# The second layer of the first expert mixture in split operands, and the first cross attention in another order

### What is the reference?

```python
# first cross attention, x is normalised first
scores = where(mask == 0, -inf, (x@Wq.T + bq) @ (ctx@Wk.T + bk).T / sqrt(128))
x = x + (softmax(scores) @ (ctx@Wv.T + bv)) @ Wo.T + bo
# first mixture, dense: every expert sees every token; wdense holds the two weights of a token
h   = gelu(xn @ w1[e] + b1[e])                 # 128 -> 512
moe = sum_e wdense[:, e] * (h @ w2[e] + b2[e]) # 512 -> 128
nonabel = moe @ expm(gens[0]) @ expm(gens[1]) @ expm(gens[2])
x = x + xn_in + abel*(1-g) + nonabel*g         # g a sigmoid of both
```

### What does the change do?

The second layer of the mixture is put in split operands as well, and turned: w2 is now the stationary operand, features lie on the output's partitions, and 512 tokens are the columns. Hidden values and w2 are split into high and low parts: GpSimd rounds the hidden values and splits w2, VectorE makes the low hidden part. The weight of a token now varies along a row, so the weights go out to DRAM and come back broadcast, one row set per expert; VectorE multiplies and adds in two operations of 512 columns. The turned sum needs no transposes behind the loop, and they go.

In the first attention the exponentials' work, the output weights and the bias of scores leave their places: squares and output weights follow the first scores, the Horner steps lie at the last tile and in the next stage, the queries' product with the key bias goes to VectorE, and masks are made tile by tile. The generators load from the SP queue and two bias columns from the ACT queue.

```diff
+        hidden_high = [[rounded_in("r1", 4 * TOKENS)[:, c * TOKENS:(c + 1) * TOKENS] for c in range(4)],
+                       [rounded_in(name, TOKENS) for name in ("qT", "kT", "res", "hT")]]
+        hidden_low = [rounded_in(name, 4 * TOKENS)[:, :].rearrange("p (c n) -> p c n", c=4) for name in ("r3", "r4")]
+        w2_high = [rounded_in(name, DF)[:, :].rearrange("p (c d) -> p c d", c=4) for name in ("w_a", "w_bT")]
+        w2_low = rounded_in("w2", 2 * DF)[:, :].rearrange("p (s c d) -> p s c d", s=2, c=4)
...
+            def load_token_rows(e):
+                sp.dma_start(token_rows[e % 2], token_weights[e:e + 1, :].broadcast_to([P, TOKENS])).then_inc(sem(f"d_rows_loaded{e % 2}"), 16)
...
+            sp.wait_ge(sem("d_w_tokenT"), GROUPS)
+            sp.dma_start(token_weights, w_tokenT).then_inc(sem("d_weights_stored"), 16)
+            sp.wait_ge(sem("d_weights_stored"), 16)
+            for e in range(2):
+                load_token_rows(e)
...
-            expm_add(2, 1)
-            make_mask(0)
-            expm_add(1, 2)
-            expm_add(0, 3)
-            add_q_bk(0)
-            make_mask(1)
-            add_q_bk(1)
-            pool_add_row(gp, "b", 0, bo_row, ("b_w", 2))
-            for t in range(2, TILES):
+            for t in range(TILES):
                 make_mask(t)
                 add_q_bk(t)
-                if t == 3:
-                    pool_add_row(gp, "b", 1, bo_row, ("b_w", 2))
+                if t == 2 or t == 5:
+                    pool_add_row(gp, "b", t // TPG, bo_row, ("b_w", 2))
+            for k in range(3):
+                expm_add(2 - k, k + 1)
...
+            def round_hidden(e, slot):
+
+                for n in range(8):
+                    c, g = n // GROUPS, n % GROUPS
+                    wait_alone(gp, "d_gelu", 8 * e + (n + 1))
+                    nc.gpsimd.tensor_copy(d_hidden(slot, 0, c, g).bitcast(fp32r), hidden(slot)[:, c, g * GW:(g + 1) * GW]).then_inc(sem("d_high"), 1)
+
+            def split_w2(e, slot):
+
+                wait_alone(gp, f"d_w2_loaded{slot}", 8 * (e - slot) + 16)
+                nc.gpsimd.tensor_copy(w2_part(slot, 0).bitcast(fp32r), w2[:, slot, :, :]).then_inc(sem("d_w2_split"), 1)
+                gp.wait_ge(sem("d_w2_split"), 2 * e + 1)
+                nc.gpsimd.tensor_tensor(w2_part(slot, 1).bitcast(fp32r), w2[:, slot, :, :], w2_part(slot, 0), ALU.subtract).then_inc(sem("d_w2_split"), 1)
+
+            def pool_expert(e, slot, more):
+                round_hidden(e, slot)
+                split_w2(e, slot)
+                if more:
+                    pool_split_w1(gp, "d", e + 2, slot)
+
+            pool_expert(0, 0, True)
             for g in range(GROUPS):
 
                 gp.wait_ge(*nth("d_normed", g + 1))
                 nc.gpsimd.tensor_tensor(gx(x, g), gx(x, g), gx(res, g), ALU.add).then_inc(sem("d_x_res"), 1)
-            for g in range(GROUPS):
-
-                gp.wait_ge(*nth("d_x_res", g + 1))
+            gp.wait_ge(*nth("d_x_res", GROUPS))
+            gp.wait_ge(sem("d_abel_p"), GROUPS)
+            pool_expert(1, 1, True)
+            for g in range(GROUPS):
+
                 gp.wait_ge(sem("d_abel"), g + 1)
                 nc.gpsimd.tensor_tensor(gx(x, g), gx(x, g), gx(abel, g), ALU.add).then_inc(sem("d_x_abel"), 1)
-            pool_split_other_w1(gp, "d")
+            with gp.Fori(1, NE // 2 - 1) as pair_of_experts:
+                for slot in range(2):
+                    pool_expert(2 * pair_of_experts + slot, slot, True)
+            for slot in range(2):
+                pool_expert(NE - 2 + slot, slot, False)
...
+            def pe_output_weights():
+                pe.wait_ge(sem("w_a_loaded"), 16 * 3)
+                for i_ in (2, 3):
+                    i = nc.tensor.transpose(bank[7][:, i_ * P:(i_ + 1) * P], w_a[:, i_, :], ident[:, :])
+                i.then_inc(sem("b_wT_p"), 1)
+                pe.wait_ge(sem("expm_a"), 2)
+                for i_ in range(3):
+                    i = nc.tensor.matmul(bank[6][:, i_ * P:(i_ + 1) * P], square[:, i_, :], genT[:, i_, :], start=True, stop=True)
+                i.then_inc(sem("expm_p"), 1)
+                pe.wait_ge(*nth("b_wT", 1))
+                pe.wait_ge(sem("b_row_loaded"), 16 * 2)
+                nc.tensor.matmul(bank[7][:, 0:P], cols[:, BV0:BV0 + 1].broadcast_to([P, P]), w_oT, start=True, stop=False)
+                nc.tensor.matmul(bank[7][:, 0:P], ident[:, :], bo_row[:, :], start=False, stop=True)
+                nc.tensor.matmul(bank[7][:, P:2 * P], w_a[:, 1, :], w_oT, start=True, stop=True).then_inc(sem("b_w_p"), 1)
...
-            pe_horner(0)
...
-                    pe.wait_ge(sem("d_gelu"), 8 * e + 8)
+                    pe.wait_ge(sem("d_w2_split"), 2 * e + 2)
+                pe.wait_ge(sem("d_low"), 8 * e + (7 + g))
                 if not (isinstance(e, int) and e == 0):
                     pe.wait_ge(*nth("d_acc", 2 * e + g + 1))
-                for j in range(TPG):
-                    t = g * TPG + j
-                    for c in range(4):
-                        i = nc.tensor.matmul(bank[4 + g][:, j * P:(j + 1) * P], hidden(slot)[:, c, t * P:(t + 1) * P], w2[:, slot, c, :],
-                                             start=c == 0, stop=c == 3)
+                for c in range(4):
+                    for n, (w, a) in enumerate(((0, 0), (0, 1), (1, 0))):
+                        i = nc.tensor.matmul(bank[4 + g][:, :], w2_part(slot, w)[:, c, :].bitcast(fp32r), d_hidden(slot, a, c, g).bitcast(fp32r),
+                                             start=c == 0 and n == 0, stop=c == 3 and n == 2)
...
-                    i = nc.tensor.transpose(bank[3 - g][:, j * P:(j + 1) * P], moe[:, g * TPG + j, :], ident[:, :])
-                i.then_inc(sem("d_moeT_p"), 1)
...
+                i = nc.vector.tensor_tensor_reduce(out=b_sum[:, t * P:(t + 1) * P], in0=h[:, t, :], in1=w_qk[:, P + 2:2 * P + 2], scale=1.0, scalar=0.0,
+                                                   op0=ALU.mult, op1=ALU.add, accum_out=q_bk[:, t:t + 1])
...
+            def hidden_rest(e, slot):
+
+                for n in range(8):
+                    c, g = n // GROUPS, n % GROUPS
+                    v.wait_ge(sem("d_high"), 8 * e + (n + 1))
+                    nc.vector.tensor_tensor(d_hidden(slot, 1, c, g).bitcast(fp32r), hidden(slot)[:, c, g * GW:(g + 1) * GW], d_hidden(slot, 0, c, g),
+                                            ALU.subtract).then_inc(sem("d_low"), 1)
+
+            def add_weighted(e, slot, g):
+
+                wait_alone(v, f"d_rows_loaded{slot}", 8 * (e - slot) + 16)
+                v.wait_ge(*nth("d_down", 2 * e + (g + 1)))
+                nc.vector.tensor_tensor(weighted(g), bank[4 + g][:, :], gx(token_rows[slot], g), ALU.mult).then_inc(sem("d_weighted"), 1)
+                v.wait_ge(sem("d_weighted"), 2 * e + (g - 1))
+                v.wait_ge(*nth("d_acc", 2 * e + (g + 1)))
+                nc.vector.tensor_tensor(gx(moeT, g), gx(moeT, g), weighted(g), ALU.add).then_inc(sem("d_acc"), 1)
+
+            hidden_rest(0, 0)
+            for g in range(GROUPS):
+                dve_normalise(v, "d", g, x, dst=res, done="_normed")
+            hidden_rest(1, 1)
...
-                dve_accumulate(v, "d", e - 1)
-                dve_accumulate(v, "d", e)
+                hidden_rest(e, 0)
+                for g in range(GROUPS):
+                    add_weighted(e - 1, 1, g)
+                hidden_rest(e + 1, 1)
+                for g in range(GROUPS):
+                    add_weighted(e, 0, g)
```

More of the change, by code:

```diff
@@ L31, in perceiver, with rounded_in @@
     with ctx:
+        home = {}
         def sb(name, shape, dt=fp32):
+            home[name] = (nc.sbuf_base + 31) // 32 * 32
             return ctx.enter_context(nc.sbuf_tensor(name, shape, dt))
+        def rounded_in(name, n):
+            return nc.alloc_sbuf_tensor_at(name + "_rounded", [P, n], fp32, offset=home[name])
         sems = {}
@@ L164, in perceiver @@
         w_token = sb("w_token", [P, NE, TILES])
-        w_tokenT = r6[0:NE, 3 * TOKENS:4 * TOKENS]
+        w_tokenT = r6[0:NE, BPT * NK:BPT * NK + TOKENS]
+        token_weights = nc.dram_tensor("token_weights", [NE, TOKENS], fp32).ap()
+        token_rows = [r1[:, 4 * TOKENS:5 * TOKENS], r6[:, 3 * TOKENS:4 * TOKENS]]
+        hidden_high = [[rounded_in("r1", 4 * TOKENS)[:, c * TOKENS:(c + 1) * TOKENS] for c in range(4)],
[3 more added lines that the diff above has]
+        w2_low = rounded_in("w2", 2 * DF)[:, :].rearrange("p (s c d) -> p s c d", s=2, c=4)
         causal_r = parts[:, 0:512]
@@ L277, in perceiver @@
         b_sum = qT
-        w_qk = w_aT[:, :, :].rearrange("p i n -> p (i n)")[:, 0:P + 3]
-        w_vo = w_aT[:, :, :].rearrange("p i n -> p (i n)")[:, P + 4:2 * P + 4]
+        w_qk = w_aT[:, :, :].rearrange("p i n -> p (i n)")[:, 0:2 * P + 2]
+        w_vo = w_a[:, 1, :]
         w_oT = w_a[:, 0, :]
@@ L334, in hidden, with d_hidden, w2_part, weighted @@
```

(170 more changed lines are left out.)

37 lines of the change are left out of this document (11 added, 26 removed).

### What does the profiler show before the change?

How to read it: one execution, slowest core, us unless ns; L and a number is a source line. 1 busy time by engine, 2 the same in 40 slices (tenths; PEclk the granted TensorE clock), 3 DMA queues, 4 the chain that set the end, 5 groups by cost and what they waited for, 6 DMA issues and landing times.

```text
span 556.7 us, 13228 instructions
## 1 busy us (share of the span) xinstructions
PE 476.5 (86%) x4798; PEld 379.2 (68%) x4798; DVE 328.3 (59%) x1153; ACT 267.7 (48%) x708; POOL 195.2 (35%) x305
## 2 busy tenths in 40 slices
PE   4996694999999996699999999855877497999996
PEld 4863583899999996366666766543576376788885
DVE  4376666522122215579888889874394657655555
ACT  2563643444344432277777788726736180322220
POOL 4684752131111130355655565420453301112110
PEclk9999797798999999789999999987899697899999
DMA  9924000000111120011100130000000000012111
GB/s 242 275 61 132 23 2 2 1 26 13 39 38 38 38 94 2 0 40 40 41 30 11 38 96 1 2 1 0 1 3 22 1 0 1 1 29 57 28 38 38
DMA packets 30960, 21.50 MB, mean 39 GB/s; under 512 B 3824, under 2 KB 28864, under 8 KB 30912
## 3 DMA queue, kind: packets, MB, share of 16 engines
q1 hardware_dynamic: 30080, 20.47, 13.2%
q10 hardware_dynamic: 832, 0.39, 0.3%
HBM read 20.33 MB, written 0.52 MB: 37 GB/s over the span
## 4 chain that ended last, share of the span: by engine, by line
PE 58%; DVE 15%; issue 9%; POOL 9%; ACT 7%; DMA 1%; POOLq 0%; SPq 0%; DVEq 0%
PE bank L352 15%; PE bank L1095 10%; PE bank L1370 5%; POOL rstd L490 2%; ACT r L1513 2%; POOL r L662 2%; PE bank L1211 2%; PE bank L784 2%; DVE h L744 2%; ACT r L1547 2%; DVE r L818 1%; PE bank L1182 1%; DVE head_max L817 1%; DVE r L1784 1%; PE bank L954 1%
## 5 line engine op out<-in xcount | busy, mean ns | idle before, releaser
L352 PE MATMUL bank<-parts 128*128 128x512 f32 x384 | 100.3, 416 | 1.5 <-DVE r L1904 1.1
L352 PEld LDWEIGHTS bank<-parts 128*128 128x128 f32 x384 | 74.8, 201 | 20.8 <-DVE r L1904 4.8
L898 DVE SCALAR_TENSOR_TENSOR kT<-bank,w_token,kT 128x128 f32<-128x128 f32 x120 | 33.9, 344 | 62.8 <-PE bank L1095 52.6
L1477 ACT ACTIVATE r<-bank,b_now 128x512 f32<-128x512 f32 x64 | 43.3, 690 | 47.4 <-PE bank L352 47.3
L1513 ACT ACTIVATE r<-r,e_min 128x257 f32<-128x257 f32 x128 | 63.3, 498 | 4.8 <-DVE e_min L1784 4.6
L1095 PE MATMUL bank<-w,r 128*128 128x128 f32 x512 | 58.6, 275 | 0.0
L1095 PEld LDWEIGHTS bank<-w,r 128*128 128x128 f32 x512 | 58.1, 192 | 0.3
L554 POOL CAST parts<-w 128x512 fp32r<-128x512 f32 x16 | 9.8, 612 | 109.9 <-DMA w<-in_L_ffn_w 48.9
L1784 DVE CUSTOM_DVE_ANT_0 r<-bank,r 128x257 f32<-128x257 f32 x128 | 46.9, 421 | 2.1 <-PE bank L1198 1.0
L490 POOL TENSOR_TENSOR rstd<-var_eps,minus_half 128x4 f32<-128x4 f32 (+1 forms) x14 | 17.1, 1223 | 85.6 <-DVE var_eps L731 67.5
L1589 ACT ACTIVATE r<-bank 128x512 f32<-128x512 f32 x32 | 19.2, 599 | 50.8 <-PE bank L352 50.8
(11 more groups left out here) (330 smaller groups left out, 998.8 us busy)
## 6 DMA issues: line engine op xcount, KB each, us to landing
r<-in_mask_Bx1x1xS_ik SPq DMA_DIRECT2D x8, 514.0 KB, 3.8
r<-in_ctx SPq DMA_DIRECT2D x8, 512.0 KB, 7.1
w<-in_L_ffn_w SPq DMA_DIRECT2D x16, 256.0 KB, 2.9
r<-in_mask_BxSxS_ik SPq DMA_DIRECT2D x2, 514.0 KB, 6.5
w<-in_L_ffn_W SPq DMA_DIRECT2D x8, 128.0 KB, 2.3
w<-in_L_ffn_V SPq DMA_DIRECT2D x8, 128.0 KB, 2.3
w<-in_L_ffn_W_out SPq DMA_DIRECT2D x8, 128.0 KB, 2.1
x<-in_x SPq DMA_DIRECT2D x1, 512.0 KB, 5.1
```

Source lines behind the costliest of these rows:

```text
L352: i = nc.tensor.matmul(out, w1_part(slot, w)[:, cols_].bitcast(fp32r), gx(x_part(a), g).bitcast(fp32r), start=n == 0, stop=n == 2)
L898: i = nc.vector.scalar_tensor_tensor(moe[:, t, :], bank[4 + g][:, j * P:(j + 1) * P], w_token[:, :, :].rearrange("p e t -> p (e t)")[:, ba ...
L1477: nc.scalar.activation(hidden(slot)[:, c, g * GW:(g + 1) * GW], bank[n % 4][:, :], ACT.Gelu, bias=b1_now[:, slot, c:c + 1]).then_inc(sem(" ...
```

### How long did it take before?

| | |
|---|---|
| median of 3 runs | 555.31 us (553.57 to 558.19) |
| the profiled execution | 558.41 us, its span on the core 556.7 us |
| busy in the span | PE 476.5, weight loads 379.2, DVE 328.3, ACT 267.7, POOL 195.2 us |
| first attention, scores of tile 0 start | 22.4 us |
| mixture, first matmul of expert 0 | 99.2 us |
| mixture, last second-layer matmul ends | 214.0 us |
| window 125 to 215 us, busy of 90 | PE 89.58, DVE 20.45, ACT 35.10, POOL 14.01 |
| same window, mean granted TensorE clock | 0.98 of full speed |

### Did it help?

Change in run time: +0.93%.

The changed kernel takes 559.83 us (median of 20, 558.11 to 563.5) against 554.21 us before (median of 20): 1.0093 times the time before, 95% interval 1.0074 to 1.0112, slower by about 5.2 us by that ratio (the medians differ by 5.6). The profiled execution took 559.56 us, its span 557.8 us.

What follows compares the result with a forecast made beforehand. The prediction took GpSimd and VectorE, which make the mixture's operands and hold each other up, as the new limit instead of TensorE. Sum: 555.3 + 6 (mixture) - 3 + 2 (first attention), about 560 us, range 541 to 571.

Steps and rivals of the forecast that it cites:

- operand makers: In the first expert mixture, GpSimd and VectorE, making the second layer's operands, become the limit: likeliest 13.5 us per expert against TensorE's 11.6.
- way to the other side: In the mixture, GpSimd and VectorE interleave under 11.6 us per expert and TensorE keeps the pace: about 541 us; faster by over 1%: 0.27.
- TensorE's part: In the mixture, the new second layer takes about 5.46 us per expert instead of 7.14: 1.7 us less, about 13 over eight.
- The additivity: In the mixture, GpSimd's 8.6 us and VectorE's about 6 us per expert add, to 12.7 to 14.4 us.
- likeliest 13.5 us: Forecast time per expert in the mixture for GpSimd and VectorE together, within 12.7 to 14.4 us.
- the late start: At the mixture's start, additions into x and weights returning from DRAM delay GpSimd and VectorE; part of the 6 us later end.
- terms of the sum: Mixture's end about 6 us later; first attention 3 us gained and 2 us given back where its work is put down later.
- within 1%: Whole kernel's time within 1% of before: chance 0.25, beside 0.27 for faster and 0.48 for slower by over 1%.
- One reason given: At the mixture's start, accumulation begins only after the token weights return from DRAM; part of the 6 us, not sized alone.
- other reason: At the mixture's start, additions into x lie between the first experts; part of the 6 us, not sized alone.

### Why was the prediction right?

It said 560 us, from a TensorE that gets faster in the mixture and operand makers that don't keep up. The time is 559.83 us. The cause holds and the sign with it; where in the mixture the time is lost does not, and that the total fits so closely is luck, as shown below.

**The main cause.** The new second layer's operands are made by GpSimd casts and by VectorE subtractions that read two SBUF tiles, and these hold each other up. With the subtraction replaced by a VectorE reduction of the same count, size and bare duration (0.68 us) that reads one SBUF tile (the low hidden part is then left out of the result), and nothing else changed, the kernel took 539.54 us instead of 559.83. So the change would have made the kernel some 15 us faster, and the 20.3 us that the held-up operands cost turned that into 5 us slower. In the changed kernel a subtraction takes 1.09 us in the median, and where the two engines alternate without a pause a cast and a subtraction together take 1.02 us; side by side they would take 0.69. The prediction's way to the other side, a TensorE that keeps the pace, was put at 541 us, and that is about what came once the two no longer met.

The Trainium skill names this pair on its page "SBUF — State Buffer", section "Who interferes with whom": a VectorE instruction with two SBUF inputs contends with a GpSimd instruction that reads SBUF, and a reduction never does on this chip. The traces agree, with 1.09 us for the subtraction against 0.68 us for the reduction.

**TensorE's part was right.** The prediction put the new second layer of an expert at 5.46 us instead of 7.14. With the operands in time (the run with one SBUF operand) it took 5.49 to 5.51 us, and two experts took 23.3 us instead of 26.5.

**The additivity was right in kind, its price too high in the loop.** The prediction added the two engines' times, 8.6 us and about 6 us per expert, and called that 12.7 to 14.4 us; its own two figures give 14.6. Alternating, a cast and a subtraction take 1.02 us, less than the 1.30 us of 0.61 and 0.69, so part of each operation goes on during the other's. In the loop, second layers of experts 2, 4 and 6 begin at 145.76, 171.36 and 195.21 us:

```profile
171.36 0.73 PE L1150 MATMUL bank<-r_rounded,w_a_rounded 128*128 128x512 f32 x2
...
195.21 0.73 PE L1150 MATMUL bank<-r_rounded,w_a_rounded 128*128 128x512 f32 x2 [0.26 <-DVE aT L1778]
```

That is 12.4 us per expert, and 11.9 from expert 4 on, only 0.3 us above the 11.65 of the run in which TensorE never waits. Before, it was 13.3 us. So inside the loop the change is a gain, and the likeliest 13.5 us was the mis-sized term: the operand makers limit the start and the end of the mixture, and hardly the loop.

**Where the time goes instead.** From its first matmul to the last of its second layers the new mixture takes 120.3 us. The old one took 112.3 us in the trace of the kernel with the attention's change alone. Up to the second layer of expert 2 the new one loses 7.1 us (51.3 against 44.2); from there to the second layer of expert 6 it gains 3.6 us (49.5 against 53.1); from there to the end it loses 4.6 us (19.6 against 15.0).

Against the run with one SBUF operand, whose mixture took 99.7 us (94.83 to 194.52), it is 20.6 us longer. Of that, 9.9 us fall before the second layer of expert 2 (41.4 us after the first matmul, or 51.3), 2.9 us between it and the end of the loop, 4.75 us before the last expert's second layer (0.2 us of other matmuls, or 5.0), and 3.0 us inside it. The start: the two engines have the hidden values of expert 1, the residual and the weights to do at once, and TensorE is busy 12.6 of 20.8 us. The end: nothing is left to do on TensorE while the last operands are made. The row of that wait, from the timeline of the changed kernel (L1150 is the new second layer; in brackets the idle time before it):

```profile
205.79 0.77 PE L1150 MATMUL bank<-qT_rounded,w_bT_rounded 128*128 128x512 f32 x1 [4.59 <-DVE aT L1778]
```

After it the granted clock was 0.50 from 205.80 to 211.20 us, the lower level, 1.2 GHz, and 1.00 from 211.80 to 214.80, the full one, 2.4 GHz: the first twelve matmuls took 5.46 us and the next twelve 2.79. The wait at the start has the same sequel: TensorE had been idle for 5.40 us, was granted 0.51 of its clock from 145.80 to 150.40 us, and the second layer of expert 2 took 7.87 us instead of 5.49. So 2.4 of the 2.9 us that the loop seems to lose, and most of the 3.0 us in the last second layer, are the clock after a wait. The prediction had the late start among its reasons, but not the end and the clock.

The Trainium skill, page "TensorE: Matmul & The Clock Gate", section "What's actually happening", names these two levels for an idle and a busy TensorE. The trace agrees, with twelve matmuls in 5.46 us after an idle stretch of 4.59 us and in 2.79 us later.

**Both terms of the sum were too small, and their errors cancel.** The mixture was put at 6 us more, a figure that the prediction didn't work out, and the attention at 1 us less (3 gained, 2 given back). Run alone, the mixture's change costs 8.9 us (6.2 to 12.5) and the attention's saves 3.7 (1.5 to 5.5). The sum of the two, 5.2 us, is close to the 5 us forecast. The size of the total is therefore luck; the sign, and the cause of the mixture's loss, are not. The chances fit the forecast badly: 560 us lies within 1% of the 555.3 it started from, yet "within 1%" got 0.25, the least of the three, and it is where the measured ratio 1.0093 (1.0074 to 1.0112) lies, near its edge.

**One reason given was wrong, the other right in part.** The prediction let the accumulation begin only when the token weights are back from DRAM. In the trace VectorE goes from the last subtraction of expert 1 (ends 125.25) into the first weighting without a wait. Its other reason for a late start was the additions into x between the first experts, among them those that bring in the residual. With the residual left out but for a column the kernel took 556.54 us, 3.3 us less. That is a part of what is lost at the start; the rest no run takes apart.

### What carries over to other kernels?

When work is moved off a full engine onto two idle ones, and one is GpSimd reading SBUF and the other reads two SBUF tiles on VectorE, count most of their summed time (here 1.02 of 1.30 us for a pair), not the longer of the two: idle share alone doesn't show it. A row of the kernel before can (there a 0.28 us operation took 0.69 beside a cast); look for such a pair first, and where the arithmetic allows it give VectorE one operand in PSUM, or an operation that reads one SBUF tile. A pipeline that has become longer pays at its first and last item, not only per item: here 2.9 of 20.6 us lay in the loop, and 2.4 of those were the slower clock after the first wait.

### What was unexpected?

Two operations that hold each other up took less than the sum of their durations: 1.02 us for a cast of 0.61 and a subtraction of 0.68 us. A GpSimd operation suffers as well as VectorE's: the casts took 1.07 us each in the dense stretch (two of them, which overlap a little, 2.09 us) instead of 0.61. And an early TensorE stretch varies between executions: the same first-layer matmuls of expert 2 with the squaring took 8.7 us in one, at a granted clock of 0.80, and 7.0 us in another, at 1.00; over the whole old mixture two single traces differ by 2.5 us where nothing in it was changed.
